# Half of the expert X matmuls behind the turns, and the token turns at the head of the round

### What does this kernel compute?

```python
h = h + y                                  # y: output of the scan
m = mean(h); v = mean((h - m)**2)          # over the 64 channels
xh = (h - m) / sqrt(v + eps)
e = argmax(xh @ router_w.T + router_b)     # one expert per token
hid = relu(xh @ W1[e] + b1[e])             # 16 hidden units
o = hid @ W2[e] + b2[e]
out = h + relu(o)
```

### What was edited?

TensorE does the turns of y at the head of a round, for quad i in place of i+1; then the first four X parts; then the turns of the marks, the last of which first waits for these four parts; then the turns of the output and of xh; and only then the second four X parts, ahead of the masks. VectorE does the addition and the mean for quad i first in its round and the variance behind the output addition, both ahead of the ReLU and of the choice of experts. ScalarE copies the next y first in its round. The loop starts at round 0 and not at -2.

```diff
-        for i in range(-2, LAST + 1):
+        for i in range(LAST + 1):
             body(i)
...
 TensorE
             def body(i):
+                if live(i, 0):
+                    pe.wait_ge(y_staged, i + 1)
+                    if not first(i):
+                        pe.wait_ge(h_done, i)
+                    if not first(i, 3):
+                        pe.wait_ge(out_made, i - 3)
+                    for n in range(2):
+                        m = pe.transpose(psum[:, 0, n * P:n * P + P], y_st[:, n, :], ident)
+                    m.then_inc(y_turned, 1)
                 if live(i, 2):
                     pe.wait_ge(x_copied, i - 1)
-                    for n, (g, b) in enumerate(X_PARTS):
-                        if n in (4, 6):
-
-                            pe.wait_ge(x_half, i * 16 - 32 + (n - 2) * 2)
-                        x_part(i - 2, g, b, n < 4)
+                    for g, b in X_PARTS[:4]:
+                        x_part(i - 2, g, b, True)
...
                     for s in range(4):
+                        if s == 3:
+
+                            pe.wait_ge(x_half, i * 16 - 24)
                         m = pe.matmul(psum[0:96, 2, s % 2 * 256 + s // 2 * P:s % 2 * 256 + s // 2 * P + P],
...
                     m.then_inc(x_turned, 1)
                 if live(i, 2):
+                    for g, b in X_PARTS[4:]:
+                        x_part(i - 2, g, b, False)
...
                     for g in range(4):
                         mask(g)
-                if live(i, -1):
-                    pe.wait_ge(y_staged, i + 2)
...
-                    m.then_inc(y_turned, 1)
...
 ScalarE
+            stage_y(0)
+
             def body(i):
+                if live(i, -1):
+                    act.wait_ge(y_turned, i + 1)
+                    stage_y(i + 1)
...
-                if live(i, -2):
-                    if i >= -1:
-                        act.wait_ge(y_turned, i + 2)
-                    stage_y(i + 2)
...
 VectorE, the order in a round
-  out_st(i-3), ReLU of group 2 (i-2), h, nsum, xc (i+1), choice (i-1), ssum, var (i+1)
+  h, nsum, xc (i), out_st(i-3), ssum, var (i), ReLU of group 2 (i-2), choice (i-1)
```

More of the change, by code:

```diff
@@ L1769, in body @@
                     relu(i, 3)
-                if live(i, -2):
-                    if i >= -1:
-                        act.wait_ge(y_turned, i + 2)
-                    stage_y(i + 2)
-                if live(i, 2):
                     act.wait_ge(o_done, i * 2 - 2)
@@ L1785, in body @@
             def body(i):
+                if live(i, 0):
+                    h = h_all[:, bass.ds(i * 4, 4), :]
+                    dve.wait_ge(y_turned, i + 1)
+                    dve.tensor_tensor(h, h, psum[:, 0, 0:256].rearrange("p (s d) -> p s d", s=4), ALU.add
+                                      ).then_inc(h_done, 1)
+                    dve.wait_ge(h_done, i + 1)
+                    dve.memset(h_seen[:, :], 0.0)
+                    dve.tensor_reduce(nsum[:, :], h, AX.X, ALU.add, negate=True).then_inc(nsum_done, 1)
+                    dve.wait_ge(nsum_done, i + 1)
+                    if not first(i):
+                        dve.wait_ge(xh_done, i)
+                    dve.scalar_tensor_tensor(xc[:, :, :], nsum[:, :].unsqueeze(2).broadcast_to([P, 4, C]),
+                                             1.0 / C, h, ALU.mult, ALU.add).then_inc(xc_done, 1)
                 if live(i, 3):
@@ L1793, in body @@
                                              ).then_inc(out_made, 1)
+                if live(i, 0):
+                    dve.wait_ge(sq_done, i + 1)
+                    dve.tensor_reduce(ssum[:, :], sq[:, :, :], AX.X, ALU.add).then_inc(ssum_done, 1)
+                    dve.wait_ge(ssum_done, i + 1)
+                    dve.tensor_scalar(var[:, :], ssum[:, :], 1.0 / C, LN_EPS, ALU.mult, ALU.add
+                                      ).then_inc(var_done, 1)
                 if live(i, 2):
@@ L1800, in body @@
                                       ).then_inc(relu_dve, 1)
[L1801 to L1814, removed]
                 if live(i, 1):
@@ L1837, in body @@
                                       ).then_inc(chosen, 1)
[L1838 to L1843, removed]
             steps(dve, body)
```

### Where does the old version spend its time?

One profiled execution on the slowest core, in us unless ns is written; L12 is line 12 of the kernel. 1 busy time (PEld: TensorE's weight loads), 2 busy tenths in 40 slices (PEclk: granted clock), 3 DMA queues, 4 the chain that ended last, 5 costly groups with the idle time before them and its releaser, 6 DMA issues. The chain is left out here.

```text
span 619.9 us, 17933 instructions
## 1 busy us (share of the span) xinstructions
PE 537.8 (87%) x6889; PEld 369.4 (60%) x6890; DVE 485.3 (78%) x879; ACT 410.7 (66%) x723; POOL 350.1 (56%) x388
## 2 busy tenths in 40 slices
PE   3698899998999999999567666569999999999994
PEld 3433789887999889998223222335555555555552
DVE  3888788887888888886699999767777777777762
ACT  2676688887888888888697667224646454555552
POOL 6502357776778977784799498553333333333320
PEclk9999799998999999999897798969999999999998
DMA  9602222224322222220000000000010101010101
GB/s 192 104 5 44 57 54 55 59 56 68 66 64 62 62 59 61 57 48 11 1 0 0 0 1 1 3 2 18 21 25 20 25 20 25 19 27 20 26 19 26
DMA packets 62379, 23.00 MB, mean 37 GB/s; under 512 B 45781, under 2 KB 62293, under 8 KB 62293
## 3 DMA queue, kind: packets, MB, share of 16 engines
q1 hardware_dynamic: 61472, 21.69, 17.1%
q10 hardware_dynamic: 692, 0.13, 0.2%
q0 software_dynamic: 128, 0.00, 0.0%
HBM read 5.02 MB, written 4.19 MB: 15 GB/s over the span
## 5 line engine op out<-in xcount | busy, mean ns | idle before, releaser
L709 DVE TENSOR_REDUCE work<-psum 128x16 f32<-128x1024 f32 x64 | 78.0, 1218 | 34.4 <-PE psum L544 34.4
L644 ACT ACTIVATE work<-work 128x1024 f32<-128x1024 f32 x64 | 67.8, 1059 | 22.5 <-DVE work L714 22.4
L714 DVE TENSOR_TENSOR work<-psum,work 128x1024 f32<-128x1024 f32 x64 | 78.3, 1224 | 2.2
L652 ACT ACTIVATE work<-psum 128x512 f32<-128x512 f32 x128 | 70.8, 615 | 3.7 <-PE psum L559 2.8
L559 PE MATMUL psum<-kc,work 128*128 128x128 f32 x512 | 69.4, 280 | 3.6 <-ACT work L644 3.2
L1641 POOL TENSOR_TENSOR m_rstd<-m_var,m_mhalf 128x4 f32<-128x4 f32 x32 | 32.2, 1007 | 61.8 <-DVE m_var L1842 61.8
L575 PEld LDWEIGHTS psum<-work 128*64 128x64 f32 x2048 | 62.3, 138 | 5.4 <-issue 5.1
L575 PE MATMUL psum<-work 128*64 128x18 f32 x2048 | 65.5, 212 | 0.0
L559 PEld LDWEIGHTS psum<-kc,work 128*128 128x128 f32 x512 | 60.6, 144 | 8.1 <-ACT work L644 3.3
L1747 ACT ACTIVATE hid<-psum,b1c 128x512 f32<-128x512 f32 x96 | 58.9, 684 | 8.8 <-PE psum L1656 8.8
L1664 PE MATMUL psum<-x_t,w1x 64*64 64x256 f32 x1024 | 64.4, 390 | 0.0
(11 more groups left out here) (197 smaller groups left out, 1223.6 us busy)
## 6 DMA issues: line engine op xcount, KB each, us to landing
work<-big_bc SPq DMA_DIRECT2D x256, 32.0 KB, 2.0
h_all<-in_x SPq DMA_DIRECT2D x16, 256.0 KB, 5.2
work<-big_a SPq DMA_DIRECT2D x32, 128.0 KB, 2.2
out<-out_st SPq DMA_DIRECT2D x128, 32.0 KB
w1x<-in_L_ffn_W SPq DMA_DIRECT2D x2, 128.0 KB, 3.9
kc<-constants SPq DMA_DIRECT2D x1, 202.0 KB, 2.9
w2x<-in_L_ffn_W SPq DMA_DIRECT2D x1, 128.0 KB, 2.8
work<-in_L_tok_qkv_w ACTq DMA_DIRECT2D x2, 32.0 KB, 3.5
```

The lines of the kernel that those rows point to most:

```text
L644: act.activation(prob[:, f], prob[:, f], ACT.Exp).then_inc(prob_done, 1)
L652: act.activation(prob_t[:, f, 4 * half:4 * half + 4, :].rearrange("p j q -> p (j q)"), banks[4 + half][:, :], ACT.Copy).then_inc(prob_t_do ...
L709: dve.tensor_reduce(top[:, f, :].rearrange("p (g h) -> p g h", g=4), sc, AX.X, ALU.max).then_inc(top_done, 1)
L714: dve.tensor_tensor(prob[:, f].rearrange("p (g h) k -> p g h k", g=4), sc, top[:, f, :].rearrange("p (g h) -> p g h", g=4).unsqueeze(3).br ...
```

### What were the times without the change?

| | before |
|---|---|
| median of 3 runs | 622.63 us |
| the profiled execution | 621.63 us, span 619.9 us |
| last stage, first instruction to the end | 402.2 to 619.9 us |
| distance from one copy of mark_t to the next, in the steady stretch | 6.24 us (546.17 to 552.41) |
| TensorE busy from 545 to 570 us | 24.03 of 25.00 us |
| VectorE, ScalarE, GpSimd busy there | 19.14, 13.57, 8.92 us |
| granted TensorE clock there | 1.00 |

### Faster or slower?

Slower: a run takes 0.65% more time than it did.

The changed kernel takes 625.43 us (median of 13 runs, 621.42 to 629.67) where the kernel before took 621.60 us in the same comparison. The ratio is 1.0065, with a 95% interval of 1.004 to 1.0091. The change makes the kernel slower by about 4 us.

A forecast was written before the change was run, and what follows sets the result against it. The prediction took TensorE to bound the last stage, except for ScalarE's copy of mark_t. Its sum was 622.6 - 7.8 (idle gap) + 3.8 (tiling changes) - 1.5 (stage start) = 617.1, so 617 us, range 611.5 to 621.5.

The forecast's parts named there:

- the gap that the change closes: TensorE idle during ScalarE's copy of mark_t, last stage: 0.24 us per round, covered whole by half the X parts, 7.8 us saved.
- the one foreign step: Last stage: ScalarE's copy of mark_t, 0.60 us, the only step in the chain of waits outside TensorE.
- The fear that the last W2 group would find its ReLU late: W2 stage, with the y turns moved away: the last group should still find its input, about 0.1 us to spare.
- VectorE's room: VectorE in the last stage: about 0.5 us of room.
- the price of a change of cutting: TensorE, two more tiling changes per round: 0.06 us exposed at each, 0.12 us per round, 3.8 us added in all.
- strongest way to be slower: Last stage: tiling changes cost 0.2 us each, ReLUs 0.1 us late; 0.5 us per round, about 629 us; slower: 0.09.
- where the y turns stood: Between masks and W2: moving the y turns away removes about 0.27 us of filler ahead of the last W2 group.
- the waits on x_half: Last stage: they cost little now and save little; no time was counted for them.
- the start of the stage: VectorE no longer waits 1.11 us for the next quad's xh before the first logits: 1.5 us saved, once.

### Why was the prediction wrong?

The forecast was 617 us, with 611.5 to 621.5 as the range and a chance of 0.79 on faster. Measured were 625.43 us against 621.60, ratio 1.0065 (1.004 to 1.0091): slower, outside the range.

**The main cause.** TensorE sets the length of a round of the last stage, and the new order makes it change the cutting of its array (the whole array, 128 x 64, 64 x 64 or strips of 32 rows, as each group of matmuls uses it) 7 times per round and not 5. The two changes more cost 0.32 us per round and one badly placed wait 0.10 us, together 0.42 us, where the gap that the change closes was 0.24 us. Measured one by one, in us per round:

| step | round | what shows it |
|---|---|---|
| kernel before | 6.24 | |
| y turns moved to the head, X parts uncut | 6.47 | +0.23: logits first behind the masks, 0.59 for 0.39 |
| X parts cut, with the wait for the first half out of the way | 6.32 | -0.24 for the gap closed, +0.09 left for the cut |
| that wait in the turns of the marks, the change as made | 6.42 | +0.10: marks 0.42 for 0.35, output turns 0.25 for 0.23 |

Over some 31 rounds, 0.18 us in the steady stretch (0.16 on their average) is 5 us. The largest cost is the place of the y turns. With these moved to the head and the X parts uncut, the kernel took 629.05 us against 622.67. With the y turns in one block with the other turns, in a bank of their own, with the wait late and VectorE's ReLU ahead of its variance, the same matmuls took 618.86 us against 623.36 and 6.19 us per round.

That it is the change of cutting, and not the change from one type of numbers to another, can be seen in the same traces: the marks (bf16) behind the y turns (f32) take 0.22 us, and the output turns (f32) behind the marks 0.23 us, as short as any turns, while the marks directly behind the X parts take 0.35 us.

**What held.** The limit is TensorE with ScalarE's copy of mark_t as the one foreign step, and the second X half covers that copy whole: the copy is off the chain of waits, and the 0.24 us of idle matmul time in front of the masks are gone from every round. The fear that the last W2 group would find its ReLU late came to nothing: W2 takes 1.75 us, 1.73 before. VectorE's room sufficed in the order that the change gives it. With the X parts cut alone, and VectorE's list and the place of the y turns as before, it did not: VectorE's marks held up TensorE by 0.29 us per round and the kernel took 630.88 us against 622.67.

**What failed, first: the price of a change of cutting.** The prediction said that weight loads pause 0.42 us at such a change, "mostly hidden behind matmuls", and put 0.06 us on each, 0.12 us per round. Nothing in the rows supported so small a number. The measured prices are 0.23 us for the change in front of the logits and 0.09 us for the cut of the X parts, 0.32 us together, and in kernels with other orders 0.135 us each for two more (one more cut of the X parts: 6.69 us per round for 6.42) and 0.13 us for one fewer in front of the marks. A first group on the whole array takes 0.12 to 0.20 us longer than the same group behind another of its kind (marks 0.35 for 0.22, output turns 0.37 for 0.25, logits 0.59 for 0.39), and a block of X parts pays 0.15 to 0.16 us each time it is cut. The Trainium skill has a rule on these changes, in "TensorEngine Tiling (Array Packing)", section "Key Properties": "Mode switching requires drain". The traces agree in that weight loads pause some 0.4 us and the next group takes longer where matmuls on the whole array follow parts of it (0.17 us of pause the other way round, in front of the X parts); at the change from the logits to W2 (128 x 128 to 128 x 64) no pause is seen.

The prediction's own strongest way to be slower had this price, 0.2 us at each change, with ReLUs that come late by 0.1 us, and came to about 629 us; it gave 0.09 to a kernel slower by over 0.3%. Its sum of 0.5 us per round is near the 0.42 us paid, but partly by luck: the ReLUs did not come late, and the 0.1 us came from the wait that is the third step below.

The price of a cut could have been estimated before. In a steady round of the kernel before, eight weight loads of the X parts come 0.43 us behind the last eight (start us, us, instruction):

```profile
550.89 0.24 PEld L1664 LDWEIGHTS psum<-x_t,w1x 64*64 64x64 f32 x8 [0.19 <-PE psum L1664]
551.32 0.24 PEld L1664 LDWEIGHTS psum<-x_t,w1x 64*64 64x64 f32 x8 [0.19 <-PE psum L1664]
```

So 32 matmuls need 4 x 0.43 = 1.72 us where the chain had 1.89. The 0.17 us left over are what a block pays once, and what it pays again when it is cut. The runs bear this out: blocks of 32, 16 and 8 of these matmuls took 1.89, 1.02 and 0.59 us, each 0.16 to 0.17 us more than their share of 1.72.

**Second: where the y turns stood.** The prediction counted their old place as 0.27 us of filler that the ReLUs might miss (in the chain of waits they take 0.37 us). It didn't ask what they did for the logits. Both use the whole array, and side by side they shared one entry; apart, each pays its own, and the logits take 0.59 us for 0.39.

**Third: the wait on x_half.** The prediction said that the waits on x_half "cost little now and save little", which holds for the old ones, and gave the new one no term. The new wait, before the fourth turn of the marks, costs 0.10 us per round. It stands there right behind the X matmuls that it waits for: by their modelled ends these end 0.06 us after the first of the turns has started. Moved behind the turns it costs nothing that the trace shows (6.32 us per round for 6.42; the kernel took 623.39 us against 622.67).

**Fourth: the start of the stage.** The prediction counted 1.5 us saved there, as VectorE no longer waits for xh of the next quad before it takes up the first logits. VectorE does take them up earlier, 7.93 us after the stage's first instruction and not 9.88. But the first mask matmul comes at 13.53 us for 13.46. The timeline of the changed kernel at the start:

```profile
412.67 0.29 DVE L1826 TENSOR_TENSOR lg<-psum,rb_row 128x128 f32<-128x128 f32 x1 [0.49 <-PE psum L1722]
...
412.99 1.99 PE L1664 MATMUL psum<-x_t,w1x 64*64 64x256 f32 x16
...
416.35 1.99 PE L1664 MATMUL psum<-x_t,w1x 64*64 64x256 f32 x16
...
418.27 0.13 PEld L1656 LDWEIGHTS psum<-mark_t,off 32*128 32x128 bf16 x4 [0.76 <-issue]
```

An X half takes 1.99 us there and 1.09 later. The granted clock is 0.50, the lower level of 1.2 GHz, until 419.0 us. The second half now stands between the first marks and the first masks at that clock, and it takes back all that VectorE had saved. In the kernel before, the X parts had run as one block of 3.69 us before the first marks came, and the clock rose to 1.00 between 414.2 and 414.7 us, ahead of the first masks. How much of this belongs to the new order is open: with the wait on x_half moved and all else the same, the clock of the profiled execution rose between 414.4 and 414.9 us, the second half took 1.36 us, and the first mask matmul came 13.08 us after the stage's first instruction. That is 0.4 us saved, where 1.5 were forecast. The runs don't show why the clock rose at different times.

**The sum with the measured terms:** 0.24 us won; 0.23 + 0.09 + 0.10 = 0.42 us paid; 0.18 us lost per round, 5 us over the rounds with the milder first and last ones; nothing from the start, 0.5 us back at the end: 621.6 + 4.5 = 626 us, near the 625.43 us measured.

### What carries over to other kernels?

Where TensorE sets the pace, count in its list how often neighbouring groups of matmuls differ in how they cut the array, and price each such border from the trace: the time of a block less its own stream of loads, and the same group first behind another cutting against behind its own kind. Here a border more or fewer changed a round by 0.09 to 0.23 us, and the two that this change added cost 0.32 us, more than the gap of 0.24 us that they filled; keep groups of the same cutting together, and put a filler only where no new border arises. A wait for matmuls just issued is better placed behind other work of the same engine (0.10 us per round less here). Before groups are joined, look which of them share a bank of PSUM and wait for its reader.

### What did the runs show that was not expected?

- The price of a border depends on which group comes first behind it: 0.20 us for the logits (four f32 weight loads of 128 columns, 64 columns streamed each), 0.13 us for the marks (bf16, 96 columns), 0.12 to 0.15 us for the turns of the output (0.37 us for 0.25 or 0.22). In front of W2, behind the logits, no pause of weight loads is seen. The runs don't show why.
- Cutting the X parts with VectorE's list left as it was gave a slower kernel (ratio 1.0127) than the whole change (1.0065), by a loop through two engines in which neither is busy all the time: TensorE's matmuls waited 0.29 us per round and VectorE's ReLU up to 1.2 us.
- The turns of y and of the output write to one bank of PSUM. When they were brought together, the second waited 0.38 us per round for VectorE to read the first, and the kernel took 634.09 us against 622.18. With one of them in another bank the wait was gone and the kernel took 618.86 us against 623.36. VectorE's ReLU was moved in the same step, so the 15 us between these two kernels are not shown to be the bank's alone.
